# Graph network, LSTM and masked attention on one core: the mask added in PSUM by an identity product, K spread by transfers

## The edit

The mask is no longer added by VectorE. An identity product in fp32r writes it into the score banks first, and the score products are added on top. A graph's scores take two banks, each with two heads, made by two products over 64 rows each; maximum and exponential read them from PSUM. K is copied out once (`k_t`) and put into the zero-padded `k_exp`, now 6 banks instead of 12, by four transfers on the sync queue. K, Q and V share one bank, and Q moves to the slot behind K. The weighted sums have one bank instead of two. The loop of the sync queue is written out instead of looping.

```diff
@@ storage @@
-        mask = sb("mask", [T, T])
+        mask = sb("mask", [T, T], F32R)
+        ident_r = sb("ident_r", [128, 128], F32R)
-        k_exp = early[:, 16 * BANK:28 * BANK].rearrange("p (r h c) -> p r h c", r=3, h=HEADS)
-        masked = part(late, 0, 2)
+        k_exp = early[:, 16 * BANK:22 * BANK].rearrange("p (r h c) -> p r h c", r=3, h=2)
+        k_t = part(early, 22, 1)[:, 0]
-        TRANSPOSES, K_AND_V, Q, SCORES, PROB_T, WEIGHED = 0, 1, 2, 3, 5, 6
+        TRANSPOSES, KQV, SCORES, PROB_T, WEIGHED = 0, 1, 2, 6, 7
@@ sync queue @@
-            for g in turns(sp, -2, 2, NG - 3, NG + 1, 3):
+            for g in map(Turn, range(-2, NG + 2)):
...
+                if exists(g, -1):
+                    sp.wait_ge(k_out, seen(g.times(1, 2)))
+                    sp.wait_ge(ones_made, 2 * SKIPS + 1)
+                    if g.number >= 2:
+                        sp.wait_ge(scores_made, seen(g.times(GB, -4)))
+                    for h in range(HEADS):
+                        rows = of(h, HD)
+                        sp.dma_start(k_exp[rows, g.ring(3, 1), h % 2], k_t[rows]).then_inc(k_spread, 16)
@@ ScalarE @@
-                        last = nc.scalar.activation(by_head(prob[:, m])[:, h], by_head(masked[:, m])[:, h],
+                        last = nc.scalar.activation(by_head(prob[:, m])[:, h],
+                                                    bank[:, SCORES + 2 * m + h // 2, of(h % 2)],
                                                     ACT.Exp, bias=neg_max[:, m, h:h + 1])
...
                 if b == 2 and exists(g, -1):
                     act.wait_ge(k_made, seen(g.times(1, 2)))
+                    act.wait_ge(k_spread, seen(g.times(16 * HEADS, 16 * HEADS)))
+                    nc.scalar.activation(k_t, bank[:, KQV], ACT.Copy).then_inc(k_out, 1)
+                if b == 3 and exists(g, -1):
+                    act.wait_ge(q_made, seen(g.times(1, 2)))
...
-                    for h in range(HEADS):
-                        rows = of(h, HD)
-                        last = nc.scalar.activation(k_exp[rows, nxt, h], bank[rows, K_AND_V], ACT.Copy)
-                    last.then_inc(k_spread, 1)
-                    act.wait_ge(q_made, seen(g.times(1, 2)))
-                    nc.scalar.activation(q_t[:, nxt], bank[:, Q], ACT.Copy, scale=HD ** -0.5).then_inc(q_out, 1)
+                    nc.scalar.activation(q_t[:, g.ring(3, 1)], bank[:, KQV], ACT.Copy, scale=HD ** -0.5).then_inc(q_out, 1)
@@ VectorE @@
-                    nc.vector.tensor_tensor(by_head(masked[:, m]), by_head(bank[:, SCORES + m]),
-                                            rows_of(mask[:], HEADS), ALU.add).then_inc(masked_made, 1)
-                    dve.wait_ge(masked_made, seen(g.times(GB, b + 1)))
-                    nc.vector.tensor_reduce(neg_max[:, m], by_head(masked[:, m]), AX_X, ALU.max,
+                    nc.vector.tensor_reduce(neg_max[:, m].rearrange("p (n h) -> p n h", n=2),
+                                            bank[:, SCORES + 2 * m:SCORES + 2 * m + 2, 0:2 * T].rearrange(
+                                                "p n (h c) -> p n h c", h=2), AX_X, ALU.max,
                                             negate=True).then_inc(max_made, 1)
@@ TensorE @@
-                    pe.wait_ge(masked_made, seen(g.times(GB, b - 1)))
-                    nc.tensor.matmul(by_head(bank[:, SCORES + m]), q_t[:, now, of(b)],
-                                     k_exp[:, now, :, of(b)], start=True, stop=True).then_inc(scores_made, 1)
+                    pe.wait_ge(prob_made, seen(g.times(GB, b - 1)))
+                    halves = [bank[:, SCORES + 2 * m + pair, 0:2 * T].rearrange("p (h c) -> p h c", h=2)
+                              for pair in range(HEADS // 2)]
+                    for half in halves:
+                        nc.tensor.matmul(half, ident_r[:], mask[:].rearrange("p (o c) -> p o c", o=1).broadcast_to([128, 2, T]),
+                                         start=True, stop=False)
+                    for pair, half in enumerate(halves):
+                        rows = of(pair, 2 * HD)
+                        last = nc.tensor.matmul(half, q_t[rows, now, of(b)], k_exp[rows, now, :, of(b)],
+                                                start=False, stop=True)
+                    last.then_inc(scores_made, 1)
...
-                    pe.wait_ge(attended_made, seen(g.times(GB, b - 4)))
+                    pe.wait_ge(attended_made, seen(g.times(GB, b - 3)))
...
-                    pe.wait_ge(q_out, seen(g.times(1, 1)))
-                    product(bank[:, Q], wqk_hi[:, of(0, D)], wqk_lo[:, of(0, D)], x1t_hi[:], x1t_lo[:], True,
+                if b == 2 and exists(g, -1):
+                    pe.wait_ge(k_out, seen(g.times(1, 2)))
+                    product(bank[:, KQV], wqk_hi[:, of(0, D)], wqk_lo[:, of(0, D)], x1t_hi[:], x1t_lo[:], True,
                             True).then_inc(q_made, 1)
                 if b == 3 and exists(g, -1):
-                    pe.wait_ge(k_spread, seen(g.times(1, 2)))
-                    per_graph(K_AND_V, x1_t, wqkv[:, of(2, D)], v_made)
+                    pe.wait_ge(q_out, seen(g.times(1, 2)))
+                    per_graph(KQV, x1_t, wqkv[:, of(2, D)], v_made)
```

More of the change, by code:

```diff
@@ L143, in gnn_lstm_attention @@
         eps = sb("eps", [128, GB])
-        early = sb("early", [128, 28 * BANK])
+        early = sb("early", [128, 25 * BANK])
         late = sb("late", [128, 18 * BANK])
@@ L254, in gnn_lstm_attention @@
         k_made = counter("k_made")
+        k_out = counter("k_out")
         k_spread = counter("k_spread")
@@ L260, in gnn_lstm_attention @@
         scores_made = counter("scores_made")
-        masked_made = counter("masked_made")
         max_made = counter("max_made")
@@ L477, in lstm_step @@
                 if s.p == SKIPS and pair.number == 0:
-                    share = 18 * BANK // (2 * SKIPS)
+                    share = 12 * BANK // (2 * SKIPS)
                     at = 10 * BANK + (2 * s.k + s.stream) * share
@@ L664, in attention_slot @@
                 if b == 2 and exists(g, -1):
-                    nxt = g.ring(3, 1)
                     act.wait_ge(k_made, seen(g.times(1, 2)))
+                    act.wait_ge(k_spread, seen(g.times(16 * HEADS, 16 * HEADS)))
+                    nc.scalar.activation(k_t, bank[:, KQV], ACT.Copy).then_inc(k_out, 1)
+                if b == 3 and exists(g, -1):
+                    act.wait_ge(q_made, seen(g.times(1, 2)))
                     if g.number >= 2:
                         act.wait_ge(scores_made, seen(g.times(GB, -4)))
-                    act.wait_ge(ones_made, 2 * SKIPS + 1)
-                    for h in range(HEADS):
-                        rows = of(h, HD)
-                        last = nc.scalar.activation(k_exp[rows, nxt, h], bank[rows, K_AND_V], ACT.Copy)
-                    last.then_inc(k_spread, 1)
-                    act.wait_ge(q_made, seen(g.times(1, 2)))
-                    nc.scalar.activation(q_t[:, nxt], bank[:, Q], ACT.Copy, scale=HD ** -0.5).then_inc(q_out, 1)
+                    nc.scalar.activation(q_t[:, g.ring(3, 1)], bank[:, KQV], ACT.Copy, scale=HD ** -0.5).then_inc(q_out, 1)
             def lstm_step(s, pair):
@@ L698, in _ @@
             nc.vector.tensor_copy(adj_t[:], bank[:, 4, 0:T]).then_inc(setup_out, 1)
+            dve.wait_ge(consts_made, 2)
+            nc.vector.tensor_copy(ident_r[:], ident[:]).then_inc(mask_made, 1)
             dve.wait_ge(adj_in, 16)
@@ L714, in _ @@
             nc.vector.tensor_copy(wqk_hi[:], wqkv[:, 0:2 * D]).then_inc(wqk_hi_made, 1)
-            dve.wait_ge(mask_made, 1)
+            dve.wait_ge(mask_made, 2)
             dve.wait_ge(setup_out, 2)
@@ L814, in attention_slot @@
                     dve.wait_ge(weighed_made, seen(done))
-                    weighed = bank[:, WEIGHED + m, 0:HEADS * VW].rearrange("p (h w) -> p h w", h=HEADS)
+                    weighed = bank[:, WEIGHED, 0:HEADS * VW].rearrange("p (h w) -> p h w", h=HEADS)
                     nc.vector.reciprocal(rec[:, m], weighed[:, :, HD]).then_inc(rec_made, 1)
@@ L869, in attention_slot @@
                     nc.vector.tensor_copy(v_aug[:, g.ring(3), :, :, 0:HD].rearrange("p b h w -> p (b h) w"),
-                                          bank[:, K_AND_V].rearrange("p (n w) -> p n w", w=HD)).then_inc(v_out, 1)
+                                          bank[:, KQV].rearrange("p (n w) -> p n w", w=HD)).then_inc(v_out, 1)
             lstm_phase(dve, lstm_step, attention_slot)
@@ L990, in attention_slot @@
                     if b == 0:
-                        pe.wait_ge(k_spread, seen(g.times(1, 1)))
+                        pe.wait_ge(k_spread, seen(g.times(16 * HEADS, 16 * HEADS)))
                         pe.wait_ge(q_out, seen(g.times(1, 1)))
@@ L995, in attention_slot @@
                         pe.wait_ge(gate_active[GATE_O], seen(ALL_STEPS))
-                    pe.wait_ge(masked_made, seen(g.times(GB, b - 1)))
```

(21 more changed lines are left out.)

## What the kernel has to compute

```python
h = relu(einsum('ts,bsh->bth', adj, x @ Wg0 + bg0))          # x: 64 graphs x 128 nodes x 128, fp32
h = relu(einsum('ts,bsh->bth', adj, h @ Wg1 + bg1))
for p in 1..4:                                               # LSTM over windows of p nodes
    last = lstm_last(Wih[p-1], Whh[p-1], bias[p-1], windows(h, p))
    h[:, p-1::p] = last                                      # last node of each window
x = layernorm(x + h)
q, k, v = split_heads(x @ W)                                 # 4 heads of 32
scores = q @ k.T / sqrt(32) + where(adj == 0, -inf, 0)       # 128 x 128 for each graph and head
out = layernorm(x + softmax(scores) @ v)
```

## Baseline

| what | value |
|---|---|
| time, median of 3 | 553.59 us (553.22 to 555.47) |
| profiled execution: time, span | 552.97 us, 551.2 us |
| busy over the span | PE 512.7, DVE 410.3, ACT 387.3, POOL 302.6 us |
| busy in 400 to 450 us (attention) | PE 48.82, DVE 43.33, ACT 40.68, POOL 40.48 us; TensorE clock 1.00 |
| one group in attention | score product of one graph at 424.24 us, the same slot of the next group at 436.78 us |

### One profiled run, no edit

The page is one execution under the profiler, slowest core; times in us unless marked ns, Lnnn a source line. Parts: engine busy times, 40 slices in busy tenths (PEclk is TensorE's granted clock), DMA queues, the critical chain, the costliest instruction groups (busy, mean ns, idle before and its releaser), DMA issues.

```text
span 551.2 us, 10317 instructions
## 1 busy us (share of the span) xinstructions
PE 512.7 (93%) x2884; PEld 414.6 (75%) x2884; DVE 410.3 (74%) x949; ACT 387.3 (70%) x796; POOL 302.6 (55%) x395
## 2 busy tenths in 40 slices
PE   5999999699999999999999996899999999999994
PEld 4888888477877889989777775577777777777773
DVE  1566668877767767776667767788888888888885
ACT  1578777566766677677566555787878888888783
POOL 1245546763334332322544376558878888787755
PEclk9999999889999999999999999999999999999998
DMA  5521100000000000000000000001111111111001
GB/s 149 159 58 38 55 22 0 19 1 0 1 0 0 2 1 0 0 0 1 1 1 0 21 0 20 20 19 41 39 38 38 38 38 48 54 51 38 20 21 58
DMA packets 29931, 15.29 MB, mean 28 GB/s; under 512 B 944, under 2 KB 29904, under 8 KB 29904
## 3 DMA queue, kind: packets, MB, share of 16 engines
q1 hardware_dynamic: 29408, 14.62, 9.2%
q10 hardware_dynamic: 496, 0.34, 0.3%
HBM read 10.76 MB, written 4.19 MB: 27 GB/s over the span
## 4 chain that ended last, share of the span: by engine, by line
PE 41%; ACT 15%; DVE 11%; issue 6%; POOL 4%; ACTq 0%; DVEq 0%; POOLq 0%
PE bank L895 9%; PE bank L890 8%; PE bank L891 8%; ACT early L673 6%; PE bank L998 5%; PE bank L1024 5%; PE bank L1006 4%; ACT late L590 4%; DVE late L741 3%; ACT late L649 3%; POOL state_lo L475 2%; DVE late L728 2%; ACT late L596 2%; ACT late L657 1%; DVE late L732 1%
## 5 line engine op out<-in xcount | busy, mean ns | idle before, releaser
L590 ACT ACTIVATE late<-bank,gate_bias 128x512 f32<-128x512 f32 (+1 forms) x252 | 153.0, 638 | 28.9 <-PE bank L895 26.2
L475 POOL TENSOR_TENSOR seq_lo<-late,seq_hi 128x512 f32 (+3 forms) x36 | 45.4, 1261 | 103.7 <-DVE seq_hi L746 103.7
L890 PE MATMUL bank<-seq_hi,wih_hi 128*128 (+2 forms) x252 | 96.8, 384 | 3.3 <-ACT late L590 3.1
L895 PE MATMUL bank<-seq_lo,wih_hi 128*128 (+2 forms) x252 | 93.7, 372 | 2.3 <-POOL seq_lo L501 2.3
L649 ACT ACTIVATE late<-late,neg_max 128x128 f32<-128x128 f32 x256 | 81.3, 391 | 20.6 <-DVE neg_max L833 20.5
L891 PE MATMUL bank<-seq_hi,wih_lo 128*128 (+2 forms) x252 | 93.4, 370 | 0.0
L596 ACT ACTIVATE late<-late 128x512 f32<-128x512 f32 (+1 forms) x72 | 41.9, 582 | 62.8 <-DVE late L732 32.7
L475 POOL TENSOR_TENSOR state_lo<-late,state_hi 128x512 fp32r<-128x512 f32 (+1 forms) x36 | 46.8, 1301 | 65.2 <-DVE state_hi L746 65.1
L728 DVE SCALAR_TENSOR_TENSOR late<-late 128x512 f32<-128x512 f32 (+1 forms) x72 | 60.2, 836 | 23.2 <-ACT late L590 23.0
L741 DVE SCALAR_TENSOR_TENSOR late<-late 128x512 f32<-128x512 f32 (+1 forms) x72 | 51.8, 720 | 30.9 <-ACT late L596 20.2
L998 PE MATMUL bank<-early 128*128 128x512 f32 x128 | 66.5, 601 | 0.0
(11 more groups left out here) (88 smaller groups left out, 981.7 us busy)
## 6 DMA issues: line engine op xcount, KB each, us to landing
early<-in_x SPq DMA_DIRECT2D x32, 256.0 KB, 2.8
out_x<-late SPq DMA_DIRECT2D x16, 256.0 KB, 2.2
early<-in_L_gnn_Wih SPq DMA_DIRECT2D x1, 768.0 KB, 4.9
early<-in_L_gnn_Whh SPq DMA_DIRECT2D x1, 768.0 KB, 6.6
early<-in_L_gnn_Wih SPq DMA_DIRECT2D x1, 256.0 KB, 3.2
wqkv<-in_L_gnn_W ACTq DMA_DIRECT2D x1, 192.0 KB, 4.7
w<-in_L_gnn_Wg ACTq DMA_DIRECT2D x1, 64.0 KB, 2.3
adj_nat<-in_adj SPq DMA_DIRECT2D x1, 64.0 KB, 2.2
```

The lines of the kernel that those rows point to most:

```text
L475: nc.gpsimd.tensor_tensor(lo, shaped(state[:, s.stream], s.p), hi.bitcast(F32), ALU.subtract).then_inc(state_lo_made, 1)
L590: nc.scalar.activation(gates[:, s.stream, gate, 0:COLS[s.p]], bank[:, GATES_AT + gate, 0:COLS[s.p]], ACT.Tanh, bias=gate_bias[:, n:n + 1], ...
L890: nc.tensor.matmul(dst, hi, x_hi, start=start, stop=False)
L895: return nc.tensor.matmul(dst, hi, x_lo, start=False, stop=stop)
```

## On the chip

The kernel now needs 5.5% more time.

The changed kernel takes 584.91 us (median of 4 runs, 583.09 to 585.79) against 554.53 us of the kernel before, run beside it: a ratio of 1.0551 (95% interval 1.0525 to 1.0577), 30 us slower. The profiled execution's span is 584.1 us against 551.2 us.

What follows compares the result with a forecast made beforehand. TensorE sets the pace: mask products 0.92 + bank waits 0.7 - returned waits 0.5 = 1.1 us a group, 18 us over 16 groups, less about 3 us at the end: 569, shaded to 565 us, 80% range 543 to 581.

Steps and rivals of the forecast that it cites:

- K, Q and V in one bank, so that Q waits for the copy of K and V for that of Q, 0.35 us each: TensorE waits for ScalarE's copies, which stand behind the copy of the transposes: 0.35 us exposed twice a group, 0.7 us.
- The mask products, 0.23 us a slot: On TensorE, two identity products of 256 columns cost what one of 512 does: 0.23 us a slot, 0.92 us a group.
- Score products that may overlap: On TensorE, different row halves may overlap: 569 shaded to 565 us; fully side by side, about 541 us.
- About 0.5 us a group returned: TensorE's waits caused by VectorE and ScalarE come back as those engines lose work: about 0.5 us a group.
- The end gives back 3 us: The drain at the end has the mask addition in its chain and gives back about 3 us.
- K's transfers hidden: The four transfers that spread K have nearly a slot and a half before they are needed; taken as hidden.

## Afterwards

### Why the prediction was wrong

The direction was right, and so was what it rested on: TensorE has no slack in attention, so relief for VectorE and ScalarE returns only the waits that they caused. The size was wrong: 11 us slower were forecast, 30 us were measured, and the 584.91 us lie above the upper end of the range, 581 us.

The main cause of the 30 us is TensorE's time in each group, in two parts that the runs separate. The larger one: TensorE works in program order and now stands in three places of each group, about 0.5 us each, behind PSUM banks that stages newly share. With two moves, the copies of K and Q put ahead of the copy of the transposes on ScalarE and one division put ahead of a cast and a copy on VectorE, and nothing else, the kernel took 560.87 us instead of 584.91, 24 us back. The other part is the mask on TensorE: put alone into the kernel before, it cost 15 us (568.81 us). The two are not to be added, since the kernel with the mask alone keeps the old wait for the exponential and the old score products.

A group's sum from the distances of starts: mask products +0.92 us (0.23 a slot), score products -0.92 (four times 0.63 instead of 0.86), the late starts of the first 64-row product +0.40 (four times 0.10), transposes behind the score products +0.24 (0.50 instead of 0.44), Q's product, which now stands apart from K's and behind float32 work, +0.1, new waits +1.5, waits of before about -0.6: 1.6 us, of 1.7 measured in most groups (14.20 against 12.54). The prediction's sum comes to 0.85 us a group once its 4 us for overlapping halves are taken off; the 0.8 us that it lacks are waits, 13 us over 16 groups. Most of the rest lies ahead of the second group and at the end.

Step by step:

- **K, Q and V in one bank, so that Q waits for the copy of K and V for that of Q, 0.35 us each**: too small, it is about 0.5 us each. The prediction set two copies of 0.59 us against a weighted sum of 0.84 us. In the trace the first of the two copies starts 0.20 us after the weighted sums (430.92 against 430.72 us). The prediction had seen that the copies stand behind the copy of the transposes; it did not ask whether they had to. With the copies put first both waits vanished, and 17.6 us with them (567.28 us).
- **The weighted sums in one bank**: the step that failed by omission. The prediction has no term for it. The sums of slot 1 must wait until VectorE has divided those of slot 0, and VectorE does so only behind a cast and a copy for the next group: 0.5 us a group. With the division moved ahead of these as well, the kernel took 6.4 us less.
- **The mask products, 0.23 us a slot**: this price holds. By the distance of starts a slot's mask products seem to take 0.33 to 0.41 us, but leaving them out freed 0.23 us a slot. With both moves in place, leaving them out brought 7.2 us (553.65 us) and not the 15 us of four times 0.23 us a group, because a wait for a division, again about 0.5 us a group, took the rest.
- **Score products that may overlap**: 0.63 us instead of 0.86. The prediction took 4 us off its sum for it without working them out. The gain is 0.92 us a group; the late starts of the first 64-row products and the longer transposes behind take 0.64 us of it, and 0.28 us a group are 4.5 us over 16 groups. So the 4 us were about right, by luck. No run split the score product alone, so the net 0.28 us is read from the starts and not from a time. The Trainium skill, "TensorEngine Tiling (Array Packing)", section Key Properties, states that different tiles of the array can execute products in parallel, and that changing the tiling mode drains TensorE. The trace agrees with the first in the 0.63 us and is in line with the second in the 0.10 us by which the first 64-row product starts late; that this delay is a drain, no run here shows.
- **About 0.5 us a group returned**: the wait for the exponential before the transposes is indeed gone (about 0.5 us a group by the distance of starts before), but its return was swallowed by new waits of three times that size.
- **The end gives back 3 us**: it did not, and no row stood behind the figure. From V's last product to the end it takes 23.84 us after and 22.40 us before.
- **K's transfers hidden**: in nearly every group; one wait of 0.6 us behind a transfer shows between 400 and 500 us.

The 6.3 us ahead of the second group lie where attention starts beside the end of the LSTM. TensorE waits longer there: at 334.35 us the product of Q waits 1.93 us for K's copy, which is new, and at 348.87 us the product of K waits 2.64 us for V's copy (1.5 us before, when K and V shared a bank already). Once TensorE has stood, its granted clock is 0.66 of full speed as a mean from 345 to 360 us, between its two levels of 1.2 and 2.4 GHz (1.00 in the same stretch before). Products that start 0.23 us apart elsewhere start 0.42 us apart there (349.44 to 349.86):

```profile
348.87 0.77 PE L900 MATMUL bank<-x1t_hi,wqk_hi 128*128 128x512 f32 x1 [2.64 <-DVE early L879]
349.44 0.63 PE L901 MATMUL bank<-x1t_hi,wqk_lo 128*128 128x512 f32 x1
349.86 0.63 PE L905 MATMUL bank<-x1t_lo,wqk_hi 128*128 128x512 f32 x1
```

```profile
345.00:360.00 15.00, 10.87 (x45) 7.35 (x45) 7.87 (x20) 6.20 (x19) 6.73 (x9) 0.66 0.14 37
```

The second fence is the busy time by window: stretch, its length, PE, PEld, DVE, ACT and POOL busy, the granted clock, the DMA share and GB/s. How much of the 6.3 us is the clock and how much the waits was not tried apart. The traces of three other kernels have a clock of 0.89 in that stretch and start the second group's V product at 357.31 us (the copies of K and Q put first), 358.57 us (the division moved as well) and 355.92 us (only the mask product put into the kernel before), against 359.74 us in the changed kernel and 353.42 us before. So the delay is not the shared banks' alone, and its shares stay open.

### What to carry to other kernels

Work moved onto the engine that has no slack costs time there, whatever it frees elsewhere: here 15 us for the mask alone. Price it by leaving it out and comparing starts across it; the distance to the next start also holds what the neighbours cost. When a change takes a buffer or a bank away, list for each stage that now shares one who empties it and what stands ahead of that in the emptying engine's order: each such pair is a term of the sum, and moving the emptying step ahead in its engine's order can take the wait away, as the 24 us of the two moves show.

### What was not expected of the hardware

Two float32 products over different halves of the rows, on different banks, took 0.63 us instead of 0.86: three quarters, and not half. The first of them behind full-height work started 0.10 us late, behind an fp32r product (0.33 us instead of 0.23) as behind float32 transposes (0.54 us instead of 0.44), and the transposes behind the pair took 0.50 us instead of 0.44. The first fp32r product behind float32 work took 0.31 us instead of 0.23 by the distance of starts, but four transposes in front of one took 0.36 us instead of 0.44, so behind transposes the two together cost nothing more. In the kernels with K spread by transfers every third group is about 0.22 us longer (14.42 against 14.20 in the changed kernel), in the two others not; in the changed kernel these 0.22 us stand in the wait before the weighted sums of slot 1, and why VectorE is later there was not looked for.
